# Compressed interaction tower: the three layers spread over three rounds, and one more unit split

## The edit

Layer 2 of tile t, layer 0 of tile t + 3 and layer 1 of tile t + 2 now share a round. Layer 2's units are cut anew: 2a and 2c are native (four chunks each), and 2e, three chunks and native before, is split with its low parts on GpSimd. The high and low parts of all split units live in three places (`PARTS`), each of them given on in the order of HIGHS. GpSimd makes the three low parts of layer 2 first, then issues eight look-ups, then makes the two low parts of layer 1 and issues two look-ups. The rounds are also entered and left in other steps, and the sums over dimensions of layers 0 and 1 are stored apart from those of layer 2.

```diff
-    "2a": (NATIVE, 12, 16), "2b": (POOL, 0, 4), "2c": (NATIVE, 8, 12), "2d": (POOL, 4, 8),
-    "2e": (NATIVE, 16, C1 - 1), "2s": (STACKED, C1 - 1, C1),
+    "2a": (NATIVE, 15, C1 - 1), "2b": (POOL, 0, 4), "2c": (NATIVE, 11, 15), "2d": (POOL, 4, 8),
+    "2e": (POOL, 8, 11), "2s": (STACKED, C1 - 1, C1),
 }
-SPLIT = [3, 12, 8]
+SPLIT = [3, 12, 11]
...
-FORMED = (["0a", "0b", "1a", "1b", "1c", "1d", "1e"],
-          ["0a", "0b", "2b", "2a", "2c", "2d", "1a", "1b", "2e", "1c", "1d", "1e"],
-          ["2b", "2a", "2d", "2c", "2e"])
...
-TAKEN = (["0a", "0b", "1a", "1b", "1c", "1e", "1d", "1s"],
-         ["0b", "0a", "2a", "2c", "2b", "1a", "2d", "2e", "2s", "1b", "1c", "1e", "1d", "1s"],
-         ["2a", "2c", "2b", "2d", "2e", "2s"])
+AHEAD = (3, 2, 0)
+FIRST = -AHEAD[0]
+WHOLE = TILES - AHEAD[0]
+
+FORMED = ["2b", "2c", "2d", "2e", "2a", "0a", "0b", "1b", "1e", "1d", "1c", "1a"]
+HIGHS = ["2b", "2d", "2s", "2e", "0a", "1b", "1s", "1d", "1c"]
+OWN_LOWS = ["2s", "0a", "1s", "1c"]
+POOL_LOWS = ["2b", "2d", "2e", "1b", "1d"]
+TAKEN = ["2c", "2b", "2a", "2s", "2d", "2e", "0b", "0a", "1s", "1e", "1b", "1d", "1a", "1c"]
 RING = 4
-POOL_RING = 2
...
+PARTS = {"0a": 0, "1c": 0, "2b": 1, "2e": 1, "1b": 1, "2d": 2, "1d": 2}
+PLACES = 3
...
-            rows_free(2, 0)
-            gather(2, 0, 0, SLOTS)
-            low_parts(START, "1b")
-            low_parts(START, "1d")
-            rows_free(3, 1)
-            gather(3, 1, 0, EARLY)
-
-            def turn(t, half):
+            for tile in (2, 3):
+                rows_free(tile, tile % 2)
+                gather(tile, tile % 2, 0, SLOTS)
+            low_parts(-2, "1b")
+            low_parts(-2, "1d")
+            rows_free(4, 0)
+            gather(4, 0, 0, EARLY)
+            low_parts(-1, "1b")
+            low_parts(-1, "1d")
+
+            def turn(t, half, look_up=2):
+
                 low_parts(t, "2b")
-                gather(t + 3, 1 - half, EARLY, MIDWAY)
                 low_parts(t, "2d")
-                low_parts(t, "1b")
-                gather(t + 3, 1 - half, MIDWAY, SLOTS)
-                rows_free(t + 4, half)
-                low_parts(t, "1d")
-                gather(t + 4, half, 0, EARLY)
...
+                low_parts(t, "2e")
+                if look_up > 0:
+                    gather(t + 4, half, EARLY, SLOTS)
+                if there(t + 2):
+                    low_parts(t, "1b")
+                    low_parts(t, "1d")
+                if look_up > 1:
+                    rows_free(t + 5, 1 - half)
+                    gather(t + 5, 1 - half, 0, EARLY)
...
+                act.wait_ge(prod_ready, count(FORMED, t, unit))
+                i = PARTS[unit]
+
+                n = count(HIGHS, t, unit, of_place(i)) - 1
+                if not isinstance(n, int) or n > 0:
+                    act.wait_ge(parts_used[i], n)
+                copy(parts_hi[:, i, 0:end - first, :], prod[:, slot(t, unit), 0:end - first, :]).then_inc(hi_ready, 1)
...
+            def turn(t, finish=True):
+                two, zero, one = there(t), there(t + 3), there(t + 2)
+                second = there(t + 1)
+                if one:
+                    factor1(t)
+                    direct0(t)
+                if two:
+                    high_parts(t, "2b")
+                    high_parts(t, "2d")
+                if one:
+                    factor1_swapped()
+                if two:
+                    high_parts(t, "2s")
+                if second:
+                    factor2(t)
+                if two:
+                    high_parts(t, "2e")
+                if zero:
+                    high_parts(t, "0a")
+                if second:
+                    direct1(t)
+                    factor2_swapped(t)
+                if one:
+                    high_parts(t, "1b")
+                    high_parts(t, "1s")
+                    high_parts(t, "1d")
+                if two and finish:
+                    outputs2(t)
+                if there(t + 4):
+
+                    act.wait_ge(own_lo_ready, count(OWN_LOWS, t, "1s"))
+                    copy_rep(t + 4)
+                if one:
+                    high_parts(t, "1c")
...
+            def turn(t, half, more=True):
+                for letter in "qrp":
                     reload_spread(t, letter, half)
-                if write:
-                    write_x0(t + 3, 1 - half, more)
...
+                if there(t + 4):
+                    write_x0(t + 4, half, more)
+                    reload_rotations(t, half)
```

More of the change, by code:

```diff
@@ new lines, with there, at, units_of @@
+TAKEN = ["2c", "2b", "2a", "2s", "2d", "2e", "0b", "0a", "1s", "1e", "1b", "1d", "1a", "1c"]
+RING = 4
+PARTS = {"0a": 0, "1c": 0, "2b": 1, "2e": 1, "1b": 1, "2d": 2, "1d": 2}
+PLACES = 3
+def there(tile):
+    return not isinstance(tile, int) or 0 <= tile < TILES
+def at(r, round_):
+    return isinstance(r, int) and r == round_
+def units_of(steps, r):
+    units = [u for u in steps if there(r + AHEAD[int(u[0])])]
+    return sorted(units, key=lambda u: u[0] != "1") if at(r, -2) else units
+def count(steps, r, unit=None, of=lambda u: True, ago=0):
+    def number(units):
+        return sum(of(u) for u in units)
+    def upto(units):
+        return number(units[:units.index(unit) + 1]) if unit else 0
+    if isinstance(r, int):
+        r -= ago
+        return sum(number(units_of(steps, q)) for q in range(FIRST, r)) + upto(units_of(steps, r))
+    return count(steps, 0, of=of) + upto(steps) - number(steps) * ago + r * number(steps)
@@ L123, with of_kind, of_place, of_parts @@
+def of_kind(kind):
+    return lambda u: UNITS[u][0] == kind
+def of_place(i):
+    return lambda u: PARTS.get(u) == i
+def of_parts(u):
+    return u in PARTS
+def slot(r, unit):
+    return (count(FORMED, r if isinstance(r, int) else 0, unit) - 1) % RING
+assert len(FORMED) % RING == 0
+assert all(sorted(steps, key=lambda u: u[0] != "2") == steps for steps in (FORMED, HIGHS, OWN_LOWS, POOL_LOWS, TAKEN))
 H1 = 512
@@ L264, in tower @@
         pool_lo_ready = sem("pool_lo_ready")
-        used = {NATIVE: sem("native_used"), OWN: sem("own_used"), POOL: sem("pool_used"),
-                STACKED: sem("stacked_used")}
+        native_used = sem("native_used")
+        stacked_used = sem("stacked_used")
+        parts_used = [sem("parts_used_%d" % i) for i in range(PLACES)]
         x1_ready = sem("x1_ready")
@@ L300, in low_parts @@
                 _, first, end = UNITS[unit]
[L301 to L305, removed]
+                n, i = end - first, PARTS[unit]
+                pool.wait_ge(hi_ready, count(HIGHS, t, unit, of_parts))
+                nc.gpsimd.tensor_tensor(parts_lo[:, i, 0:n, :], prod[:, slot(t, unit), 0:n, :],
+                                        parts_hi[:, i, 0:n, :].bitcast(F32), ALU.subtract
                                         ).then_inc(pool_lo_ready, 1)
@@ L356, in _ @@
                     turn(t + half, half)
[L357 to L368, removed]
+            turn(TILES - 6, 0)
@@ L369, in _ @@
+            turn(TILES - 5, 1, look_up=1)
+            turn(TILES - 4, 0, look_up=0)
+            pool.wait_ge(prod_ready, count(FORMED, WHOLE - 1, "0b"))
             nc.gpsimd.memset(wt1c_parts[:, :].bitcast(F32), 0.0).then_inc(top_zeroed, 1)
             nc.gpsimd.memset(ctx_parts[:, :].bitcast(F32), 0.0).then_inc(top_zeroed, 1)
[L371 to L374, removed]
+            for t in range(WHOLE, TILES):
+                turn(t, t % 2, look_up=0)
@@ L460, in _ @@
                 sp.dma_start(dst, src).then_inc(top_loaded, 16)
-            reload_rotations(1, 1, START)
+            reload_rotations(-3, 1)
             sp.wait_ge(x0_written[1], 16 * WRITES)
-            for letter in SPREAD:
+            for letter in "qrp":
                 load_spread(1, letter, 1)
             write_x0(2, 0)
-            def reload(t, half, write=True, more=True):
-                reload_rotations(t + 2, half, t)
-                for letter in SPREAD:
-                    reload_spread(t, letter, half)
-                if write:
-                    write_x0(t + 3, 1 - half, more)
[L474 to L480, removed]
+            reload_rotations(-2, 0)
+            write_x0(3, 1)
+            reload_rotations(-1, 1)
+            def turn(t, half, more=True):
+                for letter in "qrp":
+                    reload_spread(t, letter, half)
+                if there(t + 4):
+                    write_x0(t + 4, half, more)
+                    reload_rotations(t, half)
+            with sp.Fori(0, WHOLE - 4, 2) as t:
+                turn(t, 0)
+                turn(t + 1, 1)
+            for t in range(WHOLE - 3, TILES - 2):
+                turn(t, t % 2, more=False)
             sp.wait_ge(prod_ready, count(FORMED, TILES - 2, "2e"))
@@ L506, in _, with products @@
             dve.wait_ge(wlo_ready, 5)
-            def products(t, unit, chunk_rows, left, right, half=None):
```

(241 more changed lines are left out.)

241 lines of the change are left out of this document (86 added, 155 removed).

## The computation

```python
e = jnp.stack([tbl_f[ids[:, f]] for f in range(39)], axis=1)      # (1024, 39, 16): 39 tables, look-ups
x0 = xk = e
for idx, (W, b) in enumerate([(w0, b0), (w1, b1), (w2, b2)]):       # W: (39, 39 or 64, 128)
    z = relu(jnp.einsum('bhd,bkd,hks->bsd', x0, xk, W) + b[None, :, None])
    if idx != 2:
        xk = z[:, :64, :]                                          # the factor of the next layer
        direct.append(z[:, 64:, :])
    else:
        direct.append(z)
z = jnp.sum(jnp.concatenate(direct, axis=1), axis=-1)              # (1024, 256)
h = jnp.concatenate([z, dense_ctx], axis=1)
h = jnp.maximum(h @ W_top1 + b_top1, 0.0)
h = jnp.maximum(h @ W_top2 + b_top2, 0.0)
y = h @ W_top3
```

## Baseline

| what | value |
|---|---|
| time, median of 3 runs | 1229.76 us (1228.41 to 1230.73) |
| the profiled execution: its own time, span | 1229.84 us, 1228.0 us |
| TensorE matmul busy | 1195.4 us (97%) |
| VectorE busy | 1074.1 us (87%) |
| GpSimd busy | 916.1 us (75%) |
| ScalarE busy | 781.4 us (64%) |
| VectorE, stretch of 400 to 700 us | 274.76 us busy |
| GpSimd, the same stretch | 239.56 us busy, 42.2 us idle ahead of low parts |
| weight loads waiting for GpSimd's low parts, the same stretch | 10.8 us in 18 waits, longest 1.0 us |
| ends of the chain that ended last | GpSimd 59%, issue 25%, TensorE 12% |

### Profiler output for the unedited kernel

One profiled execution on the slowest core, in us unless ns is written; L12 is line 12 of the kernel. 1 busy time (PEld: TensorE's weight loads), 2 busy tenths in 40 slices (PEclk: granted clock), 3 DMA queues, 4 the chain that ended last, 5 costly groups with the idle time before them and its releaser, 6 DMA issues.

```text
span 1228.0 us, 14017 instructions
## 1 busy us (share of the span) xinstructions
PE 1195.4 (97%) x3894; PEld 731.6 (60%) x3894; DVE 1074.1 (87%) x695; ACT 781.4 (64%) x866; POOL 916.1 (75%) x457
## 2 busy tenths in 40 slices
PE   2899999999999999999999999999999999999999
PEld 1456666665666666566665666666556666665666
DVE  1789999999989999999999999999999999999973
ACT  1466666666666666666667666666766666676673
POOL 6687778778777877877787787778778778874540
PEclk9999999999999999999999999999999999999999
DMA  7997555566655456655556765555666555566000
GB/s 177 238 210 164 129 125 122 130 160 156 143 123 130 117 135 160 157 138 123 127 118 142 157 160 128 127 127 115 150 156 155 131 124 120 125 152 154 6 0 1
DMA packets 65547, 163.19 MB, mean 133 GB/s; under 512 B 20865, under 2 KB 38305, under 8 KB 53250
## 3 DMA queue, kind: packets, MB, share of 16 engines
q1 hardware_dynamic: 55298, 160.45, 54.9%
q0 software_dynamic: 10240, 2.64, 2.2%
HBM read 158.67 MB, written 4.20 MB: 133 GB/s over the span
## 4 chain that ended last, share of the span: by engine, by line
POOL 59%; issue 25%; PE 12%; DVE 1%; DMA 1%; ACT 1%; POOLq 0%; SPq 0%; DVEq 0%; ACTq 0%
POOL pool_lo L304 35%; POOL gathered L314 24%; PE ps L723 5%; PE ps L728 2%; PE ps L730 2%; PE ps L729 2%; DVE prod L537 1%; DMA x_rot<-x_rows 1%; PE ps L786 0%; ACT ps L821 0%; ACT pool_hi L824 0%; PE ps L788 0%; PE ps L787 0%; PE ps L796 0%; DMA gathered<-table,rows_sb 0%
## 5 line engine op out<-in xcount | busy, mean ns | idle before, releaser
L537 DVE TENSOR_TENSOR prod<-x_spread,ps 128x2048 f32<-128x2048 f32 (+1 forms) x416 | 723.3, 1790 | 101.0 <-ACT ps L821 72.5
L304 POOL TENSOR_TENSOR pool_lo<-prod,pool_hi 128x2048 fp32r<-128x2048 f32 x128 | 588.3, 4610 | 191.1 <-ACT pool_hi L824 190.7
L723 PE MATMUL ps<-prod,w_sb 128*128 128x512 f32 x1408 | 631.1, 593 | 0.5 <-DVE prod L537 0.5
L723 PEld LDWEIGHTS ps<-prod,w_sb 128*128 128x128 f32 x1408 | 266.5, 189 | 275.4 <-issue 252.0
L314 POOL DMA_INDIRECT gathered<-table,rows_sb x320 | 324.7, 1015 | 84.5 <-issue 79.0
L821 ACT ACTIVATE ps<-ps,b_sb 32x512 f32<-32x512 f32 (+1 forms) x384 | 248.1, 646 | 133.0 <-PE ps L713 114.8
L824 ACT ACTIVATE pool_hi<-prod 128x2048 fp32r<-128x2048 f32 x128 | 245.0, 1914 | 132.6 <-DVE prod L537 132.6
L728 PE MATMUL ps<-pool_lo,w_hi 128*128 128x512 f32 x512 | 230.3, 450 | 4.6 <-POOL pool_lo L304 0.8
L729 PE MATMUL ps<-pool_hi,w_lo 128*128 128x512 f32 x512 | 200.1, 391 | 0.0
L730 PE MATMUL ps<-pool_hi,w_hi 128*128 128x512 f32 x512 | 200.0, 391 | 0.0
L824 ACT ACTIVATE own_hi<-prod 128x1536 fp32r<-128x1536 f32 x64 | 108.7, 1698 | 83.7 <-DVE prod L537 83.7
(11 more groups left out here) (61 smaller groups left out, 457.8 us busy)
## 6 DMA issues: line engine op xcount, KB each, us to landing
x_spread<-x_rows SPq DMA_DIRECT2D x256, 256.0 KB, 5.8
x_rot<-x_rows SPq DMA_DIRECT2D x32, 768.0 KB, 8.0
x_rot<-x_rows SPq DMA_DIRECT2D x32, 576.0 KB, 5.2
x_spread<-x_rows SPq DMA_DIRECT2D x128, 128.0 KB, 2.8
x_rot<-x_rows SPq DMA_DIRECT2D x32, 256.0 KB, 8.4
x_rep<-x_rows SPq DMA_DIRECT2D x32, 192.0 KB, 2.9
x_rot<-x_rows SPq DMA_DIRECT2D x32, 192.0 KB, 5.3
gathered<-table,rows_sb POOLq DMA_INDIRECT x320
```

The source lines that it names most:

```text
L304: nc.gpsimd.tensor_tensor(pool_lo[:, i, 0:end - first, :], prod[:, slot(t, unit), 0:end - first, :], pool_hi[:, i, 0:end - first, :].bitca ...
L537: last = nc.vector.tensor_tensor(prod[0:rows, slot(t, unit), c - first:c - first + m, :], left(rows, c, m), right(rows, c, m), ALU.mult)
L723: mm = nc.tensor.matmul(out_ps, w_native[rows, c - native_first, :], prod[rows, slot(t, unit), c - first, :], start=begin, stop=finish)
```

## Forecast, written ahead of the run

TensorE was taken to set the pace before, and a ring of waits of about 39.9 us a turn after the change. Sum: 1230 + 111 (turns) + 13 (head) - 6 (tail) = 1348 us, range 1295 to 1385.

## On the chip

The kernel now needs 17.9% more time.

| what | before | after |
|---|---|---|
| time, median | 1229.54 us (1228.41 to 1230.73) | 1449.93 us (1446.47 to 1452.41) |
| ratio, 95% interval | | 1.179 [1.1763, 1.1818] |
| span of the profiled execution | 1228.0 us | 1448.9 us |
| start of GpSimd's first low part of turn 0 (2b) | 74.87 us | 115.78 us |
| start of that of turn 28 | 1081.37 us | 1307.81 us |

The change makes the kernel slower by 220 us. Of the difference of the spans, 220.9 us, the 28 turns hold 28 x 6.62 = 185 us and the head 115.78 - 74.87 = 41 us; the tail gives back 5.5 us.

What follows compares the result with a forecast made beforehand.

Steps and rivals of the forecast that it cites:

- Slower, because of a new ring and not because of work: In the turns: what decides is a new ring of waits, 39.7 us once round, about 39.9 with hand-overs; slower 0.87.
- TensorE saves little: Layer 2 on TensorE: six native matmuls (2.4 us) become nine split ones (2.2 us), perhaps half a microsecond of waits a turn.
- the 34.6 us that the prediction gave it: GpSimd's own work in a turn: 18.2 + 3.4 + 10 look-ups at 1.30 = 34.6 us, just under a turn.
- The ring that was priced: 2b, 2e and 1b share one place, so 2e's high parts wait for TensorE's 2b: about 39.9 us a turn.
- A second ring looks about as long: Look-ups, write to HBM, reload, copy of x0, 1c, next 2b: about as long, so little can hide the wait; not summed.
- 28 turns lose 4.0 us, 111 us: Some 28 turns each lose 4.0 us to the ring through the shared place, 111 us in all.
- Eight look-ups at 1.30 us: On GpSimd, between 2e's low part and 1b's: eight look-ups take 10.4 us of the ring.
- The head: Before the turns, one more batch of look-ups stands ahead of the first low parts: 13 us added.
- The tail: After the turns, a slightly quicker end gives back about 6 us.
- The way to the other side: GpSimd or TensorE runs far enough ahead, the ring doesn't close: 35.1 us a turn, about 1213 us; faster 0.10.

## Review

### Why the prediction was right in its direction and wrong in its size

**The main cause.** (A unit is named by its layer and a letter, so 2b is a part of layer 2's products.) The changed kernel takes 1450 us and not 1230 above all because its turn is a closed ring of waits of 42.6 us where TensorE's own work had set 35.9 us: eight look-ups on GpSimd (11.0 us), the rows written to HBM and read back (8.0), ScalarE's copy of x0 that waits for them and stands in its queue ahead of 1c's high parts (0.5 + 1.9), 1c's low parts and the next 2b on VectorE (2.3 + 2.4), 2b's high parts (2.0), GpSimd's low parts of 2b and 2d with a wait for 2e's high parts, which come late in ScalarE's order (9.2 + 1.7), and 2e's low parts (3.65). 28 turns of 6.6 us more are 185 of the 221 us. Three runs show it. One look-up more between 2e's and 1b's low parts, at equal work, added 1.27 us a turn (1486.3 us), and five fewer took 4.3 us a turn away (1331.2 us). With the copy of x0 put behind 1c's high parts, and nothing else, the turn fell from 42.57 to 41.14 us (1410.7 us): the read-back was the last link by 1.4 us, and behind it stood another ring of 41.1 us with the same look-ups in it.

**Slower, because of a new ring and not because of work: right in the main.** The prediction had said that TensorE saves little and that order decides. No engine is full in the profile after (TensorE 87%, VectorE 79%, GpSimd 73% of the span), and the same work in another order of look-ups, seven of them at the end of the turn, moved the time by 119 us. But in that order the turn was still 38.3 us, and GpSimd worked for 36.4 us of it, not for the 34.6 us that the prediction gave it: its work alone is no longer below a turn of the kernel before.

**The ring that was priced: about the right length, but not the ring that binds.** The prediction put the turn at 39.9 us by the place that 2b, 2e and 1b share: 1b's and 1d's low parts, TensorE's 1d, 1a, 1c, 2c and 2b, then 2e. That ring exists but has slack: in the turn read link by link TensorE's 2b ended at about 551.6 us and 2e's high parts began at 552.7 us, behind other work on ScalarE, and 1d's low parts were done at 535.3 us where TensorE took up 1d at 536.1 us. Without these two waits its links add up to about 40.7 us there, an estimate from that turn's rows. A sum of one ring is a lower bound of a turn only; the longest ring sets it.

**"A second ring looks about as long": the step that failed.** The prediction named the ring through look-ups, HBM, the copy of x0, 1c and 2b, and left it without a sum. Taken link by link it is 42.66 us, 2.8 us a turn and 77 us in 28 turns above what was carried. The term of the sum "28 turns lose 4.0 us, 111 us" measured 28 x 6.62 = 185 us, and that is some 74 of the 102 us by which the forecast of 1348 us was too low; the head makes the other 28.

**Eight look-ups at 1.30 us: a little too low.** They took 11.0 us, not 10.4, as the first of them ran 2.3 us: VectorE's low part of 0a ended only inside it. That delay of 1.4 us stands in the ring; no run moved 0a's low part away from there.

**The head: wrong size.** One more batch of look-ups was put at 13 us; turn 0 began 41 us later. With the low parts ahead of that batch turn 0 came 6.8 us earlier (1443.6 us). Of the rest the trace tells that TensorE was busy for 69.0 us ahead of turn 0 (171 matmuls, mean granted clock 0.88) and for 48.7 us before (129 matmuls, 0.98), so 20 us more busy time lies ahead of turn 0, where layers 0 and 1 of one more tile now stand, and about as much more is idle time of TensorE. In the same head GpSimd stood idle for 22.3 us, up to 100.2 us, until the second tile's first high parts came. What makes the idle time wasn't tried by a run. **The tail** gave back 5.5 us, near the forecast of 6 us; that TensorE was busy there for 130.1 us where it had been for 143.9 us shows that most of what it saved went into waits.

**The chances.** The way to the other side was that the ring doesn't close because an engine runs ahead, at 1213 us; no run with the change in it came below 38.3 us a turn. The range ended at 1385 us, 37 us above the sum: that leaves 1.3 us a turn above the ring that was priced, less than the 2.8 us by which the second ring is longer, and nothing for the head.

### What to carry to other kernels

Where engines pass work round in fixed orders through shared buffers, write down every ring that a new order closes and sum each link by link, those through DMA and read-back too; the turn is the longest of them and the busy shares won't show it. A wait for a transfer placed in an in-order queue makes everything behind it a link of the transfer's ring: put it behind the work that others wait for (here worth 39 us). Long issue work that nobody in the turn needs (here look-ups for tiles of later turns) belongs where its engine would wait anyway, not between two steps that a ring passes through (here worth 119 us).

### What the runs showed of the hardware that was not expected

VectorE's low parts, which read both operands from SBUF, are held up by GpSimd's low parts. Mean of one over 400 to 700 us (groups of VectorE by form, kernel before; then the changed kernel with the copy of x0 behind 1c):

```profile
L545 DVE TENSOR_TENSOR own_lo<-prod,own_hi 128x2048 fp32r<-128x2048 f32 x8 | 18.3, 2284 | 0.0
L545 DVE TENSOR_TENSOR own_lo<-prod,own_hi 128x1536 fp32r<-128x1536 f32 x8 | 14.0, 1752 | 0.0
```

```profile
L546 DVE TENSOR_TENSOR parts_lo<-prod,parts_hi 128x2048 fp32r<-128x2048 f32 x7 | 30.6, 4375 | 0.0
L546 DVE TENSOR_TENSOR parts_lo<-prod,parts_hi 128x1536 fp32r<-128x1536 f32 x7 | 26.4, 3775 | 4.0 <-ACT parts_hi L825 4.0
```

The same operation takes 2.3 us (1.75 us for the smaller one) where it meets no low part of GpSimd, and 4.4 us (3.8 us) where it does; the larger one then ends 2.2 us after GpSimd's, about its own length. Products with one operand in PSUM keep their 2.28 us in every run. It goes the other way too: a look-up that begins inside such a VectorE operation ended 0.8 us after it and took some 2 to 3 us in place of 0.94 (in the changed kernel 0a's low part ran from 512.90 to 516.69 us, and the look-up from 515.22 to 517.53 us). The Trainium skill, in "SBUF — State Buffer", section "SBUF: two separate sides", calls the port pair of VectorE and GpSimd an exclusive lock, taken for a whole instruction, also by a VectorE operation with two SBUF inputs against a GpSimd one that reads SBUF; the 4.38 us here agree.

TensorE's clock also moved. Windows of the changed kernel (us, PE busy, PEld, DVE, ACT, POOL, granted clock, DMA share, GB/s):

```profile
524.00:531.00 7.00, 3.46 (x9) 1.60 (x9) 3.64 (x5) 1.87 (x2) 6.62 (x4) 0.91 0.14 23
531.00:536.00 5.00, 5.00 (x12) 3.99 (x13) 2.18 (x1) 1.76 (x2) 4.84 (x2) 0.50 0.59 177
536.00:543.00 7.00, 7.00 (x24) 4.36 (x24) 6.30 (x3) 4.18 (x5) 1.37 (x2) 0.96 0.76 176
```

After an idle wait of 3.4 us for 1b's low parts TensorE ran some 5 us at a granted clock of 0.50, the level of 1.2 GHz, and split matmuls stood 0.43 us apart in place of 0.23. The ring of 42.66 us has no link on TensorE, so this is read here as an effect of the long turn and not as its cause. The run with the low parts ahead of the fourth batch of look-ups at the head bears it out. In its turn of 536.15 to 578.78 us TensorE waited 3.46 us at the same place, up to 566.32 us, and from 566 to 571 us the granted clock was 1.00, the level of 2.4 GHz, with split matmuls 0.23 us apart. That turn took 42.63 us all the same, so the lower clock isn't what makes the turn 42.6 us long.
